# Expert token chunks of 256, 512 and 512 in place of 512, 384 and 384

## The diff under test

The tiles of an expert are cut into chunks of 2, 4 and 4 instead of 4, 3 and 3. The numbers of units (pairs of tiles) that a chunk needs become 1, 3 and 5 instead of 2, 4 and 5. In expert 0 only the first unit is turned before step 0 (UNITS[0]), and the others after steps 0, 1, 3 and 4. All other step numbers stay.

```diff
-CHUNK = ((0, 4), (4, 3), (7, 3))
-UNITS = (2, 4, 5)
+CHUNK = ((0, 2), (2, 4), (6, 4))
+UNITS = (1, 3, 5)
...
-FIRST_TURN_AT = {1: 2, 2: 3, 3: 4}
+FIRST_TURN_AT = {0: 1, 1: 2, 3: 3, 4: 4}
```

## The computation

```python
B, L, D = x.shape                       # 8, 1024, 256
capacity = max(1, int(1.25 * N / E))    # 1280, E = 8 experts, F = 1024
...
disp = jnp.zeros((E, capacity + 1, D), x.dtype).at[se, pos].set(xf[st])
disp = disp[:, :capacity]
g = jnp.einsum('ecd,edf->ecf', disp, wg)
u = jnp.einsum('ecd,edf->ecf', disp, wu)
eo = jnp.einsum('ecf,efd->ecd', jax.nn.silu(g) * u, wd)
gathered = eo[se, jnp.minimum(pos, capacity - 1)]
contrib = gathered * (sw * keep.astype(x.dtype))[:, None]
out = jnp.zeros_like(xf).at[st].add(contrib)
```

## The kernel as it stood

| what | value |
|---|---|
| time, median of 3 | 2487.32 us |
| profiled execution, its own time | 2486.75 us |
| span of the profile | 2485.0 us |
| expert stage, first gate matmul to the end | 1720.9 to 2485 us |
| last matmul | about 2460 us |
| PE, DVE, ACT, POOL busy in 2000 to 2100 us | 97.96, 65.76, 39.13, 45.51 us |
| PE, DVE busy in 2425 to 2450 us (last expert) | 24.25, 24.93 us |
| granted clock, 1650 to 1725 us and from 1725 us | 0.50 to 0.51, then 0.97 to 1.00 |
| DVE: mask of a hidden block, 384 or 512 wide | 0.42 us |
| DVE: mask of a weight piece | 0.42 us |
| DVE: the two operations of a token split | 0.68 and 0.69 us |
| DVE: values of the next list, with a part of the weight | 1.15 us |
| GpSimd: one scatter or one gather | 1.6 us, 1.05 us |
| expert 0: first and second unit's transposes begin | 1715.40, 1718.09 us |
| expert 0: first gate matmul begins | 1720.92 us |

### Profiler output for the unedited kernel

One profiled execution on the slowest core, in us unless ns is written; L12 is line 12 of the kernel. 1 busy time (PEld: TensorE's weight loads), 2 busy tenths in 40 slices (PEclk: granted clock), 3 DMA queues, 4 the chain that ended last, 5 costly groups with the idle time before them and its releaser, 6 DMA issues. The chain is left out here.

```text
span 2485.0 us, 39153 instructions
## 1 busy us (share of the span) xinstructions
PE 2285.5 (92%) x14011; PEld 1778.1 (72%) x14011; DVE 2157.8 (87%) x2982; ACT 1723.9 (69%) x2874; POOL 1823.0 (73%) x1005
## 2 busy tenths in 40 slices
PE   8999999999999999999999998645999999999995
PEld 4566676676666766767667666534999999999995
DVE  6999999999999999999999999986676676676675
ACT  5888888889888888898888888742334334344345
POOL 3798898998989989989889899822336336336365
PEclk9999999999999999999999999976999999999998
DMA  3112221222122222221222211112122322322353
GB/s 109 61 60 69 69 77 66 73 69 77 60 69 69 77 69 69 69 78 60 69 69 77 69 65 56 60 68 72 31 64 42 83 64 43 82 64 43 83 181 145
DMA packets 88353, 178.90 MB, mean 72 GB/s; under 512 B 9041, under 2 KB 51281, under 8 KB 88161
## 3 DMA queue, kind: packets, MB, share of 16 engines
q1 hardware_dynamic: 73280, 154.11, 18.9%
q0 software_dynamic: 14880, 22.29, 5.0%
HBM read 140.20 MB, written 36.18 MB: 71 GB/s over the span
## 5 line engine op out<-in xcount | busy, mean ns | idle before, releaser
L490 POOL TENSOR_TENSOR dbu<-du,b_all 128x2048 f32<-128x2048 f32 x255 | 1158.6, 4545 | 91.4 <-DVE hst L853 57.2
L853 DVE TENSOR_TENSOR_SCAN hst<-da,dbu 128x512 f32<-128x512 f32 x1008 | 1179.2, 1207 | 33.8 <-ACT da L612 25.1
L612 ACT ACTIVATE da<-delta,a_neg 128x512 f32<-128x512 f32 x1008 | 688.4, 689 | 129.3 <-DVE hst L853 121.1
L2102 PE MATMUL gu<-x_part,w_part 128*128 128x384 f32 (+1 forms) x2304 | 490.9, 361 | 8.1 <-issue 6.5
L2102 PEld LDWEIGHTS gu<-x_part,w_part 128*128 128x128 f32 x2304 | 405.7, 190 | 42.6 <-issue 12.6
L990 PEld LDWEIGHTS hd<-ident,hst 128*128 128x128 f32 x2048 | 236.6, 142 | 228.2 <-issue 102.2
L767 DVE SCALAR_TENSOR_TENSOR yacc<-hd,c_tok,yacc 128x512 f32<-128x512 f32 x512 | 372.3, 727 | 14.1 <-PE hd L990 14.1
L990 PE MATMUL hd<-ident,hst 128*128 128x128 f32 x2048 | 318.0, 278 | 58.9 <-DVE yacc L767 57.8
L599 ACT ACTIVATE hTC<-w,c_tok 128x512 f32<-128x512 f32 x512 | 345.6, 675 | 25.2 <-PE w L990 25.0
L932 PE MATMUL gen<-xT,w_u 128*128 128x512 f32 x720 | 359.8, 598 | 3.0 <-ACT u_raw L562 1.9
L990 PEld LDWEIGHTS w<-ident,hst 128*128 128x128 f32 x2048 | 241.9, 141 | 141.7 <-issue 90.5
(11 more groups left out here) (301 smaller groups left out, 2705.5 us busy)
## 6 DMA issues: line engine op xcount, KB each, us to landing
b_all<-b_rows SPq DMA_DIRECT2D x128, 512.0 KB, 3.7
xT<-in_xT SPq DMA_DIRECT2D x16, 514.0 KB, 5.0
xT_r<-in_xT SPq DMA_DIRECT2D x16, 512.0 KB, 5.2
x_rows<-in_x SPq DMA_DIRECT2D x16, 512.0 KB, 4.8
x_dram<-x SPq DMA_DIRECT2D x16, 512.0 KB, 3.0
acc_dram<-x SPq DMA_DIRECT2D x16, 512.0 KB, 4.5
w_raw<-in_wg SPq DMA_DIRECT2D x8, 1024.0 KB, 5.0
w_raw<-in_wu SPq DMA_DIRECT2D x8, 1024.0 KB, 7.2
```

What stands on the lines that cost most here:

```text
L490: nc.gpsimd.tensor_tensor(dbu[DBU[n]][:], du[parity][:], b_n, ALU.mult).then_inc(dbu_ready, 1)
L612: nc.scalar.activation(da_bank[t % 2][:], delta[parity][:, t, :], ACT.Exp, scale=a_neg[:, t, n:n + 1]).then_inc(da_ready, 1)
L853: nc.vector.tensor_tensor_scan(hst[DBU[n]][:, t, :], decay[:], dbu[DBU[n]][:, t, :], 0.0, ALU.mult, ALU.add).then_inc(scanned, 1)
L2102: last = nc.tensor.matmul(gu_bank[n % 2][i][:, 0:width(n)], gu_part[wp][:, i, kk, f * P:(f + 1) * P], x_part[xp][:, kk, tokens_of(j)], sta ...
```

## Forecast, written ahead of the run

TensorE was taken to set the expert stage's time, its work unchanged. Losses of 18 (experts 1 to 6), 6 (expert 0) and 5 (expert 7) less 2.5 us (earlier start) made 26.5 us: 2513 us, range 2497 to 2534.

## Measured

Slower: a run takes 1.5% more time than it did.

The changed kernel took 2525.78 us (median of 7 runs, 2523.44 to 2526.66) against 2487.18 us of the kernel before beside it (8 runs). The ratio is 1.0153, 95% interval 1.0141 to 1.0164: slower by 1.5%. The profiled execution has a span of 2522.2 us, 37.2 us more than before.

A forecast was written before the change was run, and what follows sets the result against it.

The forecast's parts named there:

- TensorE's work does not change: Expert stage: an expert's 24 steps sum to 84.6 us of TensorE time before and 84.3 us after.
- VectorE's 27 us of work against 21 us of TensorE's in the first chunk: First chunk: VectorE has about 27 us of work, TensorE about 21 us with the previous expert's three wide downs.
- about 3 us in each of experts 1 to 6: First chunk: two banks let TensorE run ahead 2 to 3 us, so about 3 us are lost per expert.
- the 18 us forecast: Experts 1 to 6 together: 18 us lost in their first chunks, about 3 us in each.
- Expert 0, 6 us for four token splits: Expert 0's first chunk: four splits there and no downs in the first three steps, 6 us lost.
- The earlier start, 2.5 us: Expert 0 starts after one unit instead of two, 2.5 us sooner.
- Expert 7, 5 us for rows that come too late: Expert 7: measuring rows comes 6 us sooner, row loads can't come much earlier; VectorE waits, TensorE loses about 5 us.
- Terms of 26.5 us: Whole kernel: the sum 18 + 6 + 5 - 2.5 = 26.5 us of added time.
- The strongest way to the other side: First chunk: buffers absorb VectorE's burst, only the early start is left, and the kernel takes 2484 us.

## Review

### Why the prediction was right about the direction and too small in its main term

The main cause of the 1.5% is a queue on VectorE in the now narrow first chunk. The work for the next expert's list, two token splits and four weight masks are bound to steps 0 to 7 of an expert, and those steps shrank from about 4.2 us to 2.1 to 2.8 us of TensorE work. The loss falls in steps 4 to 7 alone: in expert 3 they took 17.5 us, with VectorE busy for 16.25 us and about 9.7 us of work for TensorE. With the same widths and the narrow chunk at the end the kernel took 2484.33 us against 2481.26 us of the kernel before beside it, 0.12% more instead of 1.53%. With the narrow chunk first, but the list prepared later and GpSimd's scatter behind its weight parts, it took 0.9995 of the kernel before. So neither the short matmuls nor the chunk widths as such cost anything; the collision in the first chunk does. A second part, 7.9 of 37.2 us, is the last expert's and has another cause, told below.

Point by point:

- TensorE's work does not change: right. Leaving the delays out, an expert's steps sum to 89.1 us before (35.1 + 27.5 + 26.5) and 89.3 us after (21.3 + 33.0 + 35.0), turns and list matmuls included.
- VectorE's 27 us of work against 21 us of TensorE's in the first chunk: TensorE's part is right (21.3), VectorE's is too high. It was busy for 25.3 to 26.2 us, with 2.7 us of that for an operation held up beside GpSimd, and for 23.4 us where the scatter stood behind. The mean durations of 0.70 us (low part at 384) and 1.15 us (values with a part of the weight), from which the sum was made, hold such held-up operations; undisturbed ones took 0.55 and 0.82 us.
- That the loss is the difference of these two sums over the chunk, less 2 to 3 us that TensorE can run ahead since the gate and up results have two banks, so about 3 us in each of experts 1 to 6: this step failed. With the measured sums (25.3 to 26.2 against 21.3 us) it gives 1 to 3 us, and the chunk loses 7.8 us. VectorE's work is not spread evenly over the chunk, and being bound to step numbers it is not done ahead: in steps 0 to 3 it was busy for 9.0 of 11.6 us and TensorE lost nothing, and steps 4 to 7 took 17.5 to 18.5 us with VectorE busy for 16.2 to 17.1. Moving list work out of steps 5 to 7 took 5.5 us off the chunk (29.1 to 23.6 us).
- GpSimd's part was not in the sum at all. A scatter of four tiles stands ahead of two low parts of weights and pushes them into step 5, where they hold VectorE's low part of the hidden block for 3.16 us instead of 0.42. With the scatter behind them the chunk took 26.7 us, 2.4 us or more less. The Trainium skill, "SBUF — State Buffer", section "Who interferes with whom", says that a VectorE instruction with two inputs in SBUF and a GpSimd instruction that reads SBUF shut each other out for the length of an instruction; the rows with 3.16 us beside 3.07 us of GpSimd agree, and here VectorE waited out two GpSimd instructions in a row. The kernel before had held-up operations too (2.04 to 2.07 us instead of 0.68 in step 4 of experts 1 to 6), and TensorE waited under 0.3 us in each of those chunks.
- A second error went the other way. I took the kernel before as free of waits. It had a pause of about 4 us an expert in steps 16 and 17, which after the change was gone from those steps: experts 1 to 6 grew by 26.2 us in all, 4.4 each, and not by about 8 each. That the 18 us forecast lie as near the 26.2 us as they do is luck: a loss sized less than half of what it was, and a gain of some 4 us an expert that was not seen. Reading its list two steps later moved that pause from step 16 to step 18, so it goes with the gathers and scatters on GpSimd and not with a place in the program. After the change ScalarE still stood still there, up to 5.7 us instead of 7.7, but TensorE did not stop; that the longer steps of 4.2 us hid the pause is likely and not shown.
- Expert 0, 6 us for four token splits: measured 6.2, but by another load. With the list work moved out and the four splits in place, its first chunk took 21.3 us instead of 27.6: the number was right by luck. The earlier start, 2.5 us: measured 2.3, and 2.7 (5.52 to 2.83 us) from the first token transpose to the first gate matmul, as the stages ahead ended 0.4 us later.
- Expert 7, 5 us for rows that come too late: measured 7.9. The mechanism is there: counted from the expert's first step, VectorE was ready for the rows 4.5 us sooner than before (6 forecast) and the rows' loads began only 0.9 us sooner, so VectorE stood 2.66 us for the rows, and TensorE 3.71 us for the product behind it; with the norm two steps later the expert took 92.1 instead of 98.7 us. The kernel as a whole was not faster for that, since the end grew from 23.4 to 28.1 us. I had left out the clock, which fell to 0.81 in the 14 us behind that wait, and the other low part that stood beside GpSimd there, 3.82 us. Neither shift of the first chunk's work mends this part: with both the last expert took 103.3 us.
- The clock is a companion, not a cause, in experts 1 to 6. In the first chunk of the changed kernel it was 0.84 to 0.94 on average, at 0.50 (1.2 GHz) for some us after gaps. But with the scatter moved, two experts at 0.87 and at 1.00 took the same 26.70 us. In the changed kernel the expert at 0.84 took 30.1 us and those at 0.94 took 29.1 to 29.4, and its next chunk 33.3 against 33.0: at most 1.3 us of the loss. The Trainium skill, "TensorE: Matmul & The Clock Gate", section "What's actually happening", has the engine at 1.2 GHz after idling. The stretches with 0.50 stand behind gaps of 0.6 to 1.8 us here, though TensorE had not idled throughout: it had worked for 2.19 us of the 4 us ahead of one of them.

Terms of 26.5 us were forecast, 37.2 us came in the profiles and 38.6 us in the medians. The strongest way to the other side, that the buffers absorb VectorE's burst, is refuted by the 31.8 us that TensorE waited for VectorE in experts 1 to 6: 12.7 us at the 256-wide matmuls for the product, 13.0 us for pieces of the next list and 6.1 us for the low part.

What stays open is what the pause with the gathers is. TensorE stopped inside a group of matmuls with nothing to wait for in the trace, and ScalarE for up to 7.7 us for a signal whose sender the profile doesn't show ("remote"), while the DMA engines had a share of 0.33 to 0.65. No run tests whether the fetch of instructions is behind it. The trace of the kernel before has a packet of the instruction queues between 1964 and 1966 us and none from 1966 to 1980 us, through the whole pause, which does not point to it. Why the pause was gone from experts 1 to 6 with the narrow chunk last is open too.

### What to carry to other kernels

When side work is bound to step numbers, cutting the steps shorter moves no work but concentrates it. Sum every engine's work over the few steps where it is bunched, not over the loop and not even over the chunk: here VectorE's 23 to 26 us did not fill a chunk of 27 to 30 us, and still steps 4 to 7 took nearly VectorE's time (16.25 of 17.5 us). Expect each such stretch to take at least the largest of its sums. Put the short chunk where the side work is thin; the same three widths gave 1.5% or 0.1% by their order alone. Before pricing a change, compare the length of each step in the trace with its matmuls, since a pause that the kernel already has can vanish or move and hide half of what the change costs.

### What the hardware showed that I had not expected

- A VectorE operation of 0.42 us took 3.15 to 3.19 us beside two GpSimd operations of 1.5 us each, once in the first chunk of each of experts 1 to 6 of the changed kernel, and 3.82 us in expert 7. In the last expert of the kernel with the norm later the operation caught was the mask of a hidden block (3.65 us instead of 0.29). With the narrow chunk last the low part of step 23 took 4.98 to 5.08 us in experts 1 to 6, and the chunk took its 20.8 us all the same.
- TensorE's clock was halved although it had not stood still: it worked for 2.19 us of a stretch of 4 us, with a gap of 1.81 us, and the next 3 us ran at 0.50 (1.2 GHz).
- In the kernel before, TensorE stopped for 0.4 to 0.9 us at a time in steps 16 and 17 with nothing to wait for in the trace, and ScalarE for up to 7.7 us before an activation, while GpSimd's gathers and scatters ran. The pause followed them when they were shifted by two steps.
